# A pipelined attention kernel: maxima moved between the stretches of value visits, and stage positions shifted

## What was changed

The positions of several entries move, `BALANCE` falls from 0.6 to 0.41, and a table `TILT` with a number for each stretch adds to or takes from its count of maxima before the counts are scaled back to the total. Value visits move from 0.13 behind a multiple of six to the multiple itself. The first value projection (`VALUES_AT`) goes from behind the visit at 48 to behind the one at 54. `REST_LAG` is read nowhere. The counts and shapes of all instructions stay.

```diff
-DVE_LAG = 0.06
+DVE_LAG = 0
 VALUE_AFTER = HELD - VISIT
-VISIT_AT, DOOR = 0.13, 1
-SUM_LAG, APPLY_LAG, REST_LAG = 3.01, 2.05, 0.7
-GATHER_AFTER, PROJECT_AFTER, DEN_AFTER, DIVIDE_AFTER, DIVIDE_STEP = 0.35, 2.81, 0.96, 2.2, 1.0
-STATS_AT, STATS_STEP, PAD_AT, PAD_STEP = 75.86, 2.7, 118.84, 17.71
+VISIT_AT, DOOR = 0, 1
+SUM_LAG, APPLY_LAG, REST_LAG = 2.85, 1.51, -12.15
+GATHER_AFTER, PROJECT_AFTER, DEN_AFTER, DIVIDE_AFTER, DIVIDE_STEP = 0.35, 2.81, 1.68, 2.12, 1.01
+STATS_AT, STATS_STEP, PAD_AT, PAD_STEP = 72.32, 2.85, 118.84, 17.71
 PREPARE_AT = (1.65, 5.68, 7.39, 10.01, 13.79, 15.48, 17.59, 27.42, 30.81, 34.37, 37.44, 41.12)
-NORMS_AT = (73.7, 77.39, 80.61, 83.14, 85.52, 88.63, 98.33, 105.76)
+NORMS_AT = (73.7, 77.39, 80.61, 83.14, 85.52, 88.63, 98.33, 105.28)
 PROJ_AT, SPREAD_AFTER = 4.69, 1.85
-VALUES_AT = (47.28, 57.77)
-BORDER, LAST_MAX = 56.34, 0.52
-ROW_AFTER = (0.96, 1.94, 3.2, 3.46)
-FETCH_AT, STORE_AT = 53.27, 142.64
+VALUES_AT = (50.02, 57.77)
+BORDER, LAST_MAX = 56.34, 0.3
+ROW_AFTER = (0.96, 1.94, 3.46, 3.7)
+FETCH_AT, STORE_AT = 51.1, 142.64
...
-MAX_WORK, BALANCE = (0.53, 0.19), 0.6
+MAX_WORK, BALANCE = (0.53, 0.19), 0.41
+TILT = (-1, 1, 0, 0, 0, -0.5, 1, -1.5, 1.0, 0, 1, 0, 0, -1, 0, -0.5, 0.5, 0.0, 0, -0.5, 0, 0.5, 0, 0, 0, -1, 0, 0, 1, 0, 0, 0, 0, 0)
...
-    shares = [max(BALANCE * m + (1 - BALANCE) * n, 0.0) for m, n in zip(shares, even)]
+    shares = [max(BALANCE * m + (1 - BALANCE) * n + TILT[int(b // VISIT)] * (b - a) / VISIT, 0.0) for m, n, (a, b) in zip(shares, even, spans)]
...
-ACT_LAG = 0.28
+ACT_LAG = 0.57
```

## What the kernel has to compute

```python
x = x + conv3x3(group_norm(x), sign(weight))        # x: (32, 64, 56, 56)
t = tokens(x)                                        # per image 3136 tokens of 64
n = layer_norm(t)
Q, K, V = n @ W_q, n @ W_k, n @ W_v                  # 32 wide
t = t + softmax(Q @ K.T / sqrt(32)) @ V @ W_o + b_o + n
m = layer_norm(t)
gate = softmax(mean(m, over images) @ Wr + br)       # 8 experts, per token
t = t + sum_e gate_e * expert_e(m)                   # three layers each
```

## Baseline

| | |
|---|---|
| median of 3 runs | 6533.35 us (6526.57 to 6533.87) |
| profiled execution | 6536.22 us |
| its span | 6534.4 us |
| TensorE busy, matmuls | 6258.1 us, 96% |
| VectorE busy | 4436.4 us, 68% |
| ScalarE busy | 4471.5 us, 68% |
| GpSimd busy | 4787.0 us, 73% |
| maxima on VectorE (line 572) | 5600 times 616 ns |
| exponentials on ScalarE (line 705) | 6400 times 501 ns |

### Profiler output for the unedited kernel

One profiled execution on the slowest core, in us unless ns is written; L12 is line 12 of the kernel. 1 busy time (PEld: TensorE's weight loads), 2 busy tenths in 40 slices (PEclk: granted clock), 3 DMA queues, 4 the chain that ended last, 5 costly groups with the idle time before them and its releaser, 6 DMA issues. The chain is left out here.

```text
span 6534.4 us, 130832 instructions
## 1 busy us (share of the span) xinstructions
PE 6258.1 (96%) x50614; PEld 2411.2 (37%) x50614; DVE 4436.4 (68%) x8406; ACT 4471.5 (68%) x10256; POOL 4787.0 (73%) x3347
## 2 busy tenths in 40 slices
PE   5999999999999999999999999999999998999999
PEld 1333333333333333333333333333333333444443
DVE  5877677777777777777777777777777634666665
ACT  1677777777777777777777777777777774666665
POOL 2788888888888888888888888888888882333322
PEclk7999999999999999999999999999999998999999
DMA  2111111111111111111111111111111012444443
GB/s 40 23 38 38 38 38 38 38 38 38 38 38 38 38 36 37 37 36 38 36 38 38 38 38 38 38 38 38 38 38 38 23 33 76 105 105 107 107 104 92
DMA packets 299465, 312.53 MB, mean 48 GB/s; under 512 B 217192, under 2 KB 274928, under 8 KB 294752
## 3 DMA queue, kind: packets, MB, share of 16 engines
q1 hardware_dynamic: 281952, 252.77, 16.6%
q0 software_dynamic: 16896, 51.40, 3.9%
HBM read 162.23 MB, written 77.18 MB: 37 GB/s over the span
## 5 line engine op out<-in xcount | busy, mean ns | idle before, releaser
L572 DVE TENSOR_REDUCE part_max<-bank 128x1 f32<-128x448 f32 x5600 | 3177.7, 616 | 971.9 <-PE bank L762 950.4
L705 ACT ACTIVATE probs<-bank 128x392 f32<-128x392 f32 x6400 | 2755.1, 501 | 1063.8 <-PE bank L769 1053.6
L479 POOL TENSOR_TENSOR psum<-probs 128x784 f32<-128x784 f32 x1024 | 1912.9, 1868 | 274.0 <-ACT probs L705 261.5
L762 PE MATMUL bank<-ks,qs 96*128 96x448 f16 x5600 | 2008.4, 359 | 91.6 <-DMA ks<-parts 54.5
L769 PE MATMUL bank<-qs,ks 98*128 98x392 f16 x6400 | 1978.2, 332 | 69.4 <-ACT probs L705 56.6
L482 POOL TENSOR_TENSOR psum<-psum,probs 128x784 f32<-128x784 f32 x1024 | 1896.8, 1852 | 148.9 <-POOL psum L479 3.0
L778 PE MATMUL bank<-probs,vs 128*32 128x392 f32 x12288 | 1562.0, 500 | 3.4 <-POOL psum L482 3.4
L780 PE MATMUL bank<-psum,ones 128*32 128x392 f32 x4096 | 1548.4, 501 | 0.0
L762 PEld LDWEIGHTS bank<-ks,qs 96*128 96x128 f16 x5600 | 544.7, 97 | 1292.5 <-DVE part_max L572 610.3
L769 PEld LDWEIGHTS bank<-qs,ks 98*128 98x128 f16 x6400 | 615.6, 98 | 866.5 <-ACT probs L705 557.5
L1090 ACT ACTIVATE h<-l_bank,xin 128x392 f32<-128x392 f32 x1024 | 637.7, 673 | 415.4 <-PE l_bank L1184 415.4
(11 more groups left out here) (152 smaller groups left out, 5413.4 us busy)
## 6 DMA issues: line engine op xcount, KB each, us to landing
xin<-in_x_dram SPq DMA_DIRECT2D x64, 784.0 KB, 8.4
xs<-x_dram SPq DMA_DIRECT2D x512, 98.0 KB, 2.5
xpk<-in_x_dram SPq DMA_DIRECT2D x64, 392.0 KB, 12.7
feat<-xn POOLq DMA_DIRECT2D x32, 784.0 KB, 5.8
t_dram<-t SPq DMA_DIRECT2D x32, 784.0 KB, 3.4
x_dram<-xn SPq DMA_DIRECT2D x32, 784.0 KB, 4.9
res<-t_dram SPq DMA_DIRECT2D x256, 98.0 KB, 2.7
out_dram<-fin POOLq DMA_DIRECT2D x256, 98.0 KB, 2.8
```

Source lines behind the costliest of these rows:

```text
L479: gp.tensor_tensor(into, one, two, ALU.add).then_inc(sum_part, 1)
L572: v.tensor_reduce(part_max[:, b, m:m + 1], m_bank[place.bank()][:, 0:MW], AX.X, ALU.max).then_inc(m_used, 1)
L705: s.activation(probs[:, held(c, k), :], s_bank[n % 3][:, 0:2 * QW], ACT.Exp, scale=scale).then_inc(p_ready, 1)
L762: mm(m_bank[place.bank()][:, 0:MW], qs[par][0:KS, b * P:(b + 1) * P], ks[par][0:KS, m * MW:(m + 1) * MW], start=True, stop=True).then_inc( ...
```

## Measured

Run time stayed within half a per cent, up by 0.5%.

The changed kernel takes 6564.12 us (median of 6 runs, 6561.34 to 6570.16) beside 6533.35 us for the kernel before: 1.005 times as long, 95% interval 1.0037 to 1.0063, 31 us more. The profiled execution has a span of 6565.7 us, and its mean granted TensorE clock is 0.979, where it was 0.988.

What follows compares the result with a forecast made beforehand. In the image pipeline TensorE goes at the pace of the slower of VectorE and ScalarE, both running dry through value visits. Gains of 0.8 and 0.2 us per slot over 33 slots give 33 us, hence 6,500 us, range 6,450 to 6,540.

Steps and rivals of the forecast that it cites:

- the moved maxima: Stretches between value visits: some five maxima per slot move out of stretches bound by VectorE, saving 0.8 us per slot.
- The third of 2.7 us: Share taken of the best saving from five moved maxima per slot, since many land in stretches already full; put at 0.8 us.
- the two terms: Maxima moved between stretches, 0.8 us per slot, and maxima filling TensorE's wait at the image border, 0.2 us per slot.
- the border: TensorE's wait for ks between images: later value projection gives little, more maxima of the older image fill waiting; 0.2 us per slot.
- the other shifts: Remaining shifts in the image pipeline: they move ScalarE's and GpSimd's order; counted as zero.
- The rival for slower: Stretches with other VectorE work overfilled: one more maximum, 547 ns, in 33 slots, 18 us longer, 6,551 us; slower: chance 0.18.

Runs made afterwards that it cites:

- the first fill: Eight spare fp32 matmuls, results overwritten, put on TensorE ahead of its wait for ks in each slot of the changed kernel: 6578.42 us.

## Review

### Why the prediction was wrong

**The main cause.** The change lengthens the time that TensorE stands idle at the border between two images, waiting for the transfer of the next image's keys (ks), from a median of 1.4 to 2.7 us. Around this wait the granted clock falls to 0.5 (1.2 GHz) in each of 30 slots, where it fell in 5 before. Four spare matmuls of 2.8 us put into that wait kept the clock at 1.00, and the kernel went from 6564.1 to 6504.6 us. So the fall of the clock costs the changed kernel about 60 us. With it the change loses 31 us; with the spare matmuls it is 29 us faster than the kernel before. Some 8 of these 29 us are the falls that the kernel before has itself, an estimate from the traces: the stretch right behind the wait takes it 3.99 us on the mean and 3.72 with the spare matmuls, in 30 slots. The mean granted clocks give the same size: 0.012 of 6534 us below full speed before, 0.021 of 6566 us after, is 78 and 138 us, 60 us more.

**Right in size: the moved maxima.** I said that moving maxima out of full stretches gains 0.8 us a slot, and filling the wait at the border with some of them 0.2. (The third of 2.7 us that I took is 0.9, and a slot lasts 164 us; neither matters here.) Undoing the table and the balance made the changed kernel 44 us slower (6608.4 us). By the traces a slot away from its border is 1.2 us shorter with them (148.49 for 149.67 us). It has three maxima less there, and these stand around the border instead; so, as far as the traces show, the two terms are one, and it is the filled wait. TensorE's waits for other engines do not show this gain: in 300 to 5200 us they fell from 88 to 40 us with the change, but to 26 without the table. With the clock kept up, the whole change gave between about 21 and 29 us, where I had summed 33.

**The step that failed: the border.** I said that ks lands at a time fixed by its issue, so that work moved off the way to it gives little, and I took a longer wait for free. The first half held: TensorE arrives 0.75 us sooner and waits longer. The second did not. For a gain of 0.2 us at the border the traces show a loss of 2.4 us a slot: 0.46 up to the end of the wait and 1.96 behind it. The latter is the clock: with the spare matmuls the same stretch took 3.72 us in place of 5.95. The rows that showed it were in the trace of the kernel before: waits for ks of 2.09 and 2.11 us (at 3188 and 3846 us) have windows behind them with a granted clock of 0.80 and 0.72, and of the waits from 800 to 4200 us that were 1.94 us or less only one, of 1.39 us, has one. The kernel before stood near the edge, and the prediction never looked at its clock by slot.

**Also wrong: nothing for the other shifts.** I said that they only reorder ScalarE and GpSimd, and counted them as zero. Two divides on VectorE that no longer have a reduction between them took away a wait of 0.41 us ahead of the first value projection, and the scores behind it went through in 1.98 us for 2.35, now that ScalarE prepares the row maximum after the exponentials and not between them. This is the earlier arrival at the border; with the first value projection (and the load of the next image) back at its old place TensorE still arrived 4.2 us behind the issue of ks. The load of the next image was another: it now goes out right behind the ks transfers, and ks lands at 6.87 us in place of 6.23 (medians behind its issue). With this load put back to its old place in the order ks landed at 6.33 us, and the kernel took 6555.3 us, 9 less.

**The rival for slower was the wrong one.** I named stretches overfilled with maxima, at 547 ns each, for 6551 us. VectorE's own waits for maxima fell (237.9 to 223.8 us in 1,280 us), and without the table the kernel is slower. The time came from the clock instead.

The Trainium skill, page "TensorE: Matmul & The Clock Gate", section "HAM oscillation — how this bites in real kernels", describes a kernel whose every tile starts at the half clock because of a transfer's wait ahead of it. The trace agrees: at all 30 borders of the changed kernel the granted clock falls to 0.5.

**Still open.** Which of the shifted positions and lags takes the 0.78 us away was not run alone, and the spare matmuls were not put into the kernel before. The early load alone, put into the kernel before, cost 20 us; its trace shows only 7 us more of waits for ks, and that the clock accounts for the rest is read from the mean clocks of its other executions (0.986 for 0.989), not from a trace.

### What to carry to other kernels

Before shortening a path that ends at a transfer's landing, look at how long TensorE will then stand idle and at the granted clock in windows of a few us behind that wait; a gain in front of it can come back as a stretch at half clock. If the wait can't be shortened, real work moved into it pays (three maxima per border: 1.2 us per slot elsewhere), and even overwritten matmuls paid here: 2.8 us of them per border saved 2 us per slot. They have to fit the wait: twice as many made the kernel slower by 14 us. Compare mean granted clocks (0.988 and 0.979) before reading anything else of two profiles; nine thousandths were twice the difference to be explained.

### What the runs showed of the hardware

In the changed kernel the clock fell at every wait for ks, 1.94 to 4.05 us long, and TensorE then worked at half clock for 5.0 us on the mean, with matmuls of 0.35 us at 0.55 to 0.58 us and of 0.51 us at 0.88 us. The length of the wait alone does not decide it: in the kernel before the clock fell behind a wait of 1.39 us and not behind one of 2.03 us, and with the next image's load put back it did not fall behind one of 3.10 us. VectorE still took 0.62 us for a maximum and ScalarE 0.50 us for an exponential while TensorE was at half clock. An fp32 matmul of 392 columns on 128 rows shows as two of 0.33 us from start to start; reckoned as one, it made the first fill twice as long as meant.
